# Who lays z into PSUM ahead of the LSTM products: ScalarE for two gates in every second unit, and in turns with TensorE in the last sweep

**Trace summary.** How to read it: one execution, slowest core, us unless ns; L and a number is a source line. 1 busy time by engine, 2 the same in 40 slices (tenths; PEclk the granted TensorE clock), 3 DMA queues, 4 the chain that set the end, 5 groups by cost and what they waited for, 6 DMA issues and landing times.

```text
span 855.5 us, 13350 instructions
## 1 busy us (share of the span) xinstructions
PE 813.9 (95%) x4144; PEld 472.9 (55%) x4144; DVE 563.7 (66%) x1060; ACT 457.4 (53%) x941; POOL 248.7 (29%) x410
## 2 busy tenths in 40 slices
PE   3789999899999999999999999999999998999996
PEld 1344534455544444445455476666667776666674
DVE  6976765393022644523332279999995878999996
ACT  7733633320022301125565379999983334888794
POOL 3432210000000000001121146666662223666552
PEclk9999999999999999999999999999999999999999
DMA  9100001000000341111111069000000000000003
GB/s 267 59 1 1 0 1 62 2 1 1 1 0 0 95 140 36 37 33 42 50 49 38 0 269 330 4 1 1 1 2 1 1 2 1 1 1 1 1 1 122
DMA packets 18589, 35.37 MB, mean 41 GB/s; under 512 B 1282, under 2 KB 9662, under 8 KB 18145
## 3 DMA queue, kind: packets, MB, share of 16 engines
q1 hardware_dynamic: 18526, 34.55, 12.4%
HBM read 19.18 MB, written 15.36 MB: 40 GB/s over the span
## 4 chain that ended last, share of the span: by engine, by line
PE 90%; DVE 5%; issue 2%; ACT 1%; DMA 0%; POOLq 0%; POOL 0%; DVEq 0%; SPq 0%
PE ps L962 27%; PE ps L877 16%; PE ps L664 8%; PE ps L908 6%; PE ps L789 5%; PE ps L813 5%; PE ps L685 4%; PE ps L822 4%; PE ps L721 4%; PE ps L798 4%; PE ps L894 2%; DVE arena L1337 2%; PE ps L922 1%; DVE arena L1336 1%; PE ps L958 1%
## 5 line engine op out<-in xcount | busy, mean ns | idle before, releaser
L617 POOL TENSOR_TENSOR arena<-arena 128x313 f32<-128x313 f32 (+1 forms) x144 | 109.3, 759 | 500.2 <-ACT arena L1188 414.2
L962 PE MATMUL ps<-arena 128*128 128x313 f16 (+1 forms) x1792 | 248.2, 296 | 2.6 <-ACT ps L1207 1.8
L962 PEld LDWEIGHTS ps<-arena 128*128 128x128 f16 x1792 | 166.7, 97 | 83.9 <-ACT ps L1207 18.3
L1186 ACT ACTIVATE arena<-arena 128x939 f32<-128x939 f32 (+1 forms) x144 | 142.1, 987 | 84.1 <-DVE arena L1509 41.3
L1536 DVE TENSOR_TENSOR_SCAN arena<-arena 128x313 f32<-128x313 f32 (+1 forms) x144 | 150.1, 1043 | 7.3 <-POOL arena L617 7.1
L1522 DVE SCALAR_TENSOR_TENSOR arena<-ps,arena 128x936 f32<-128x936 f32 (+3 forms) x116 | 133.8, 1153 | 11.6 <-PE ps L894 7.8
L877 PE MATMUL ps<-arena 128*128 128x512 f32 (+1 forms) x384 | 134.6, 512 | 0.0
L877 PEld LDWEIGHTS ps<-arena 128*128 128x128 f32 x384 | 72.3, 189 | 61.3 <-issue 61.1
L1336 DVE TENSOR_SCALAR arena<-arena 125x500 bf16<-125x500 int16 x208 | 72.0, 346 | 26.2 <-PE ps L721 24.0
L664 PE MATMUL ps<-arena 128*125 128x512 f32 x160 | 73.0, 613 | 1.7 <-ACT arena L1068 1.3
L1211 ACT ACTIVATE arena<-arena 128x313 f32<-128x313 f32 (+1 forms) x144 | 66.5, 462 | 8.6 <-DVE arena L1536 4.4
(11 more groups left out here) (188 smaller groups left out, 870.9 us busy)
## 6 DMA issues: line engine op xcount, KB each, us to landing
zx_kept<-arena SPq DMA_DIRECT2D x1, 10000.0 KB, 27.5
arena<-in_L_gnn_w SPq DMA_DIRECT2D x4, 1024.0 KB, 13.1
arena<-in_x SPq DMA_DIRECT2D x5, 448.0 KB
x_kept<-arena SPq DMA_DIRECT2D x10, 224.0 KB
arena<-x_kept SPq DMA_DIRECT2D x1, 2240.0 KB
out<-arena SPq DMA_DIRECT2D x5, 448.0 KB
arena<-in_L_ffn_W_f SPq DMA_DIRECT2D x8, 256.0 KB, 2.7
arena<-in_L_ffn_W_i SPq DMA_DIRECT2D x8, 256.0 KB, 3.0
```

Of the source, the lines that this page charges most:

```text
L617: nc.gpsimd.tensor_tensor(g[:, 1, :], g[:, 1, :], g[:, 3, :], ALU.mult).then_inc(ig_ready, 1)
L962: mm = nc.tensor.matmul(ps[:, 4 * (n % 2) + q, 0:w], w_part[part][:, k, q, j * P:(j + 1) * P], oper[sw.source][:, k, a:a + w], start=(part ...
L1186: nc.scalar.activation(g[:, 0:3, :], z[:, 0:3, :], ACT.Sigmoid).then_inc(unit_gated, 1)
```

**Timings so far.**

- time, median of 3 runs: 856.69 us (856.2 to 856.99)
- the profiled execution: 857.25 us, span 855.5 us
- PE busy: 813.9 us, 95%
- DVE busy: 563.7 us, 66%
- ACT busy: 457.4 us, 53%
- POOL busy: 248.7 us, 29%
- chain that ended last: PE 90%, DVE 5%, issue 2%, ACT 1%

**Task.**

```python
def step(carry, x_t):
    h_prev, c_prev = carry
    combined = jnp.concatenate((x_t, h_prev), axis=1)
    f_t = jax.nn.sigmoid(combined @ W_f + b_f)
    i_t = jax.nn.sigmoid(combined @ W_i + b_i)
    c_tilde = jnp.tanh(combined @ W_c + b_c)
    c_t = f_t * c_prev + i_t * c_tilde
    o_t = jax.nn.sigmoid(combined @ W_o + b_o)
    h_t = o_t * jnp.tanh(c_t)
    return ((h_t, c_t), h_t)
_, hs = jax.lax.scan(step, (h0, c0), jnp.swapaxes(x, 0, 1))
```

**Modification.** In sweeps 6 and 7 every odd unit has two gates laid by ScalarE in one copy (o and the candidate, banks 2 and 3): its sum on VectorE takes two gates in place of three, and ScalarE's sigmoid is split in two, o from PSUM and f, i from the sum. In sweep 8 the candidate of odd units is laid by ScalarE, as in the sweeps before, and that of even units still by TensorE. The float16 products of TensorE are the same.

```diff
--- before.py
+++ after.py
@@ -480,16 +480,22 @@
 
         def laid_by_act(n):
 
-            return is_plain(n) and is_plain(n - 2) and n // U < LAST
+            return is_plain(n) and is_plain(n - 2) and (n // U < LAST or n % 2 == 1)
 
         def laid_upto(n):
             return sum(laid_by_act(m) for m in range(n + 1))
 
         def laid_by_pe(n):
-            return is_plain(n) and n // U == LAST
+            return is_plain(n) and n // U == LAST and not laid_by_act(n)
 
         def is_laid(n):
             return laid_by_act(n) or laid_by_pe(n)
+
+        def laid_from(n):
+
+            if laid_by_act(n) and KEEP < n // U < LAST and n % 2:
+                return 2
+            return 3 if is_laid(n) else 4
 
         SUMMED_BY_PE = (5, 7, 9)
 
@@ -942,7 +948,7 @@
                 done = s * U + i % Q + 1 if sw.frozen else n + 1
 
                 pe.wait_ge(z_added, n + 1 - U)
-                if is_laid(n - 2) and not laid_by_act(n):
+                if is_laid(n - 2) and (not laid_by_act(n) or laid_from(n) > laid_from(n - 2)):
                     pe.wait_ge(unit_gated, 2 * n - 3)
                 if n < U + 2:
 
@@ -951,8 +957,8 @@
                 for late in range(2):
                     pe.wait_ge(oper_ready, done - Q * (2 - late))
                     for q in range(4):
-                        laid = q == 3 and is_laid(n)
-                        if laid and not late and laid_by_act(n):
+                        laid = q >= laid_from(n)
+                        if q == laid_from(n) and not late and laid_by_act(n):
                             pe.wait_ge(tilde_laid, laid_upto(n))
                         if laid and not late and laid_by_pe(n):
                             nc.tensor.matmul(ps[:, 4 * (n % 2) + q, 0:w], ident_scaled, z4[:, q, j, a:a + w],
@@ -1165,6 +1171,9 @@
                         else:
                             act.wait_ge(oper_ready, n - LIVE + 1)
                         act.wait_ge(unit_summed, n + 1 - U)
+                        if laid_from(n) == 2:
+                            nc.scalar.activation(g[:, 2, :], ps[:, 4 * (n % 2) + 2, 0:w], ACT.Sigmoid,
+                                                 scale=1.0 / sum_scale(s))
                         nc.scalar.activation(g[:, 3, :], ps[:, 4 * (n % 2) + 3, 0:w], ACT.Tanh,
                                              scale=1.0 / sum_scale(s)).then_inc(unit_gated, 1)
                     if sw.parts:
@@ -1183,7 +1192,8 @@
 
                             act.wait_ge(oper_ready, n - FIRST_LIVE + 1)
                     z = g if sw.parts and not (sw.keep and i < Q) else z4[:, :, j, a:a + w]
-                    nc.scalar.activation(g[:, 0:3, :], z[:, 0:3, :], ACT.Sigmoid).then_inc(unit_gated, 1)
+                    added = min(laid_from(n), 3)
+                    nc.scalar.activation(g[:, 0:added, :], z[:, 0:added, :], ACT.Sigmoid).then_inc(unit_gated, 1)
                     if not is_laid(n):
                         nc.scalar.activation(g[:, 3, :], z[:, 3, :], ACT.Tanh).then_inc(unit_gated, 1)
                     if s == KEEP:
@@ -1204,7 +1214,9 @@
                 elif k == -2:
                     if laid_by_act(n):
                         act.wait_ge(unit_gated, 2 * n - 2)
-                        nc.scalar.activation(ps[:, 4 * (n % 2) + 3, 0:w], z4[:, 3, j, a:a + w], ACT.Copy,
+                        first = laid_from(n)
+                        half = 4 * (n % 2)
+                        nc.scalar.activation(ps[:, half + first:half + 4, 0:w], z4[:, first:4, j, a:a + w], ACT.Copy,
                                              scale=sum_scale(s)).then_inc(tilde_laid, 1)
                 elif k == 1:
                     act.wait_ge(cells_ready, n + 1)
@@ -1518,7 +1530,7 @@
                         else:
                             dve.wait_ge(oper_ready, n - LIVE + 1)
                     dve.wait_ge(unit_summed, n + 1 - U)
-                    summed = 3 if is_laid(n) else 4
+                    summed = laid_from(n)
                     nc.vector.scalar_tensor_tensor(out=(z if sw.keep else g)[:, 0:summed, :],
                                                    in0=ps[:, half:half + summed, 0:w], scalar=1.0 / sum_scale(s),
                                                    in1=z[:, 0:summed, :], op0=ALU.mult, op1=ALU.add).then_inc(z_added, 1)
```

**After the run.** The kernel now needs 0.94% more time.

The kernel after takes 864.80 us (median of 5 runs, 862.92 to 866.93) against 856.99 us (5 runs, 856.20 to 857.49): a ratio of 1.0094, 95% interval 1.0078 to 1.0109. It is slower by 7.8 us, where 2.0 us less was forecast.

What follows compares the result with a forecast made beforehand. VectorE was taken to bound sweeps 6 and 7 before the change and ScalarE after it, TensorE the last sweep outside its squaring units, where ScalarE is full. Sum: 856.7 - 1.3 - 0.7 = 854.7 us, range 851.8 to 857.6.

Steps and rivals of the forecast that it cites:

- VectorE is the limit of sweeps 6 and 7, with sums 2.34 us apart: In the two sweeps after the freezing sweep, VectorE sets the pace without idle time, its sums starting 2.34 us apart.
- An odd sum loses 0.33 us, so VectorE averages 2.17 us: In odd units of sweeps 6 and 7 the sum loses one gate, about 0.33 us, so VectorE averages 2.17 us.
- ScalarE becomes the limit at 2.26 to 2.29 us: In sweeps 6 and 7 an added 0.4 us activation per odd unit makes ScalarE the limit, saving 1.3 us over 28 units.
- The last sweep gains 0.7 us: the eight units that also square lose 1.4, the others gain 2.1: In sweep 8, eight squaring units lose 1.8 us less some 0.4 of slack; the other eight gain 2.1; net -0.7 us.
- The strongest way to slower: ScalarE's odd step, 2.46 us, isn't averaged; sweeps 6 and 7 gain nothing or lose 1 us; 858.6 us; slower 0.16.

**Why the prediction was wrong.**

**The main cause.** The change shortens VectorE's sum in every odd unit of sweeps 6 and 7 from 1.12 to 0.80 us. That sum reads PSUM and one operand in SBUF, and a sum over three gates took 1.12 us whether GpSimd's products ran beside it for 1.1 us (before) or for 0.7 us (after). The instructions that follow it are the scan over the cells and the operand step, which makes TensorE's next operand. They read two operands in SBUF, and they and GpSimd's products hold each other up. Before, the long sum covered most of both products; after, it no longer does, and in every second step the scan lasts 1.33 us and the operand step 1.01 us where they take 0.85 and 0.45 us with nothing beside them. From start to start the shorter sum gives back 0.26 us and the scan of the even step 0.15, while in the odd step the scan costs 0.34 us more and the operand step 0.56. Two units then take 5.18 us in place of 4.67, and the two sweeps 83.3 us in place of 76.2. With only the shorter sum put into the kernel before, and nothing more for ScalarE to do, the two sweeps took 82.2 us. With GpSimd's products cut to half their columns, all else as after, they took 72.8 us, with scans back at 0.85 us and operand steps at 0.46 us.

**What the Trainium skill says of it.** The Trainium skill, "SBUF — State Buffer", section "Who interferes with whom", states that a VectorE instruction with two SBUF inputs contends with a GpSimd instruction that reads SBUF, and that one with at most one SBUF input, outside the modes that use both ports, doesn't. Its section "Summary: rules for kernel authors" states that of the two that contend the second to issue is blocked until the first finishes. The trace agrees on who is held up: a sum over three gates at 1.12 us with 1.1 or 0.7 us of products beside it; scan, operand step and, the other way round, the product (0.96 us in place of 0.74, where the operand step still had 0.36 us to go) longer when they start second. The added time is somewhat less than the overlap of the records: 0.48 us for the scan and 0.56 us for the operand step, whose records share 0.67 us each with a product's.

**Point by point.**

- *VectorE is the limit of sweeps 6 and 7, with sums 2.34 us apart.* Right, since VectorE had no idle time there, but 0.15 us of each unit was the scan held up by GpSimd (1.00 against 0.85 us), which I took for its own length. The kernel before with GpSimd's products at half their columns ran at 2.18 us a unit on average.
- *An odd sum loses 0.33 us, so VectorE averages 2.17 us.* This step failed. The sum lost its third of a microsecond (1.12 to 0.80), but the average went to 2.59 us. I subtracted a length from one instruction and kept the others fixed, though in the timeline of the kernel before the scan starts 0.32 us before the end of a product that the shorter sum would cover even less. The third unit of sweep 6 in the kernel before had even shown the price: GpSimd's second product lay past the end of a long sum, the scan took 1.32 us, the operand step 0.95, and the next sum came 3.28 us after the last.
- *ScalarE becomes the limit at 2.26 to 2.29 us.* It did not: after, it waits 0.58 us for the sum in the even step and 0.26 us for the scan in the other. With 0.26 us of work added to ScalarE in every odd unit of the kernel before, and nothing else changed, the two sweeps stayed at 76.24 us. The term was also too large. The 2.06 us of ScalarE's work were the period less an idle time that is counted from the end of a record, though records overlap by about 0.1 us, and the added activation takes 0.31 us from start to start and not 0.4. In the kernel after, ScalarE's start-to-start distances add up to 4.12 us for two units, each taken where the next instruction didn't wait: 2.06 us a unit in place of 2.26. With GpSimd's products at half their columns the kernel after does run at 2.21 us a unit, near the forecast, but there TensorE, VectorE and ScalarE wait for one another by turns, so that nearness is luck.
- *The last sweep gains 0.7 us: the eight units that also square lose 1.4, the others gain 2.1.* Right in kind and near in size. With the change in the last sweep alone the middle lost 1.5 us, the rest gained 1.9, in all 0.35 us between the first and last sum of that sweep, and the ratio of the total is 0.9994 (0.9980 to 1.0009), no change that can be told.
- *The strongest way to slower: sum, sigmoid, product and scan follow each other so closely that the two sweeps lose up to 1 us, 858.6 us in all.* It named the close sequence of sum, sigmoid, product and scan, but as a matter of ScalarE's uneven steps, and put the loss in the two sweeps at no more than 1 us. It was 7.1 us.

**Shown and not shown.** That the shorter sum alone makes the two sweeps 6.0 us longer and that shorter products take the added length away is shown by one profile each, with differences far above the 0.01 us to which the unchanged two sweeps repeat (76.24 us in three kernels). The remaining 1.1 us (83.3 against 82.2) goes with the work moved to ScalarE. In the traces the odd operand step lasts 1.01 us against 0.95 and shares 0.67 us with a product against 0.62; no run shows that this is the reason. That the longer records are waits for SBUF is read from which instructions get longer, beside which others, and from the shorter products; no run shows the wait itself. Products of half the columns also end earlier, which shortens the chain from sigmoid to scan. The scans show no idle time in these two sweeps, but in the odd step the scan starts 0.03 us behind the end of its own product and about 0.07 us later against the end of the sum than elsewhere, so that chain can account for about 0.1 us of a pair, and not for the 0.9 us by which scan and operand step got longer.

**What to carry to other kernels.**

Before an instruction of VectorE is made shorter, see what GpSimd runs beside it: a sum with one operand in PSUM may be the cover under which GpSimd's products run for nothing, and an engine with no idle time can be full of waits that lie inside its records. Compare the shortest record of each form with its mean (0.85 and 1.00 us for the scan here); where they differ, look for a wait in the difference, since it can move with any change of phase. Look also at the one unit that took much longer than its neighbours before the change (3.28 us against 2.34 here): it may show the price of another phase. And take the engine's next limit from a run with that wait removed, not from its busy time.

**What was unexpected of the hardware.**

- What holds these instructions up counts as busy: in the kernel after the scan has records of 0.85 to 1.33 us and the operand step of 0.45 to 1.02 us, with 0.0 us idle before them in their groups.
- The pattern is stable: once the products miss their cover, sums stand 2.20 and 2.98 us apart through both sweeps; the stage took 83.33 and 83.38 us in two kernels that share only this part.
- A GpSimd product of 156 columns takes 0.46 us where 313 take 0.74, so half the columns save only 0.28 us.
